# A transformer layer on eight cores: matrix preparation in another order, and the state sum and a rest in another order in two pairs

## The diff under test

First stage: column block 7 of spectrum blocks 2 and 3 is worked after all others, in bank 0. The second stage is issued by halves: the half y = 1 of part 3 comes before spectrum block 3, the others are interleaved anew. ScalarE's squares of the spectrum move behind other work, and the second half of the squares of the query weights moves from before the scaling of part 0 to after the copy of part 3; its result goes to nb[1], so that the half is not loaded a second time. The loads of the first units come after those of the query weights. In pairs 0 and 14 VectorE does the state sum of unit b after the mask and the rest of tq for unit b2 after the attention updates of unit a.

```diff
 # SyncE
-            sy.wait_ge(m_tu, 3); sy.wait_ge(m_tv, 3)
-            for g in range(2): sy_load(sy, g)
             sy.wait_ge(m_u, 8)
             sy.wait_ge(m_gq, 4)
             sy_wq(sy, 0, wqA, 0)
-            for g in range(2, 4): sy_load(sy, g)
             # ... sbias
+            for g in range(4): sy_load(sy, g)
             sy.wait_ge(m_qq, 4)
             sy_wq(sy, 1, wqA, 1)
...
-            sy.wait_ge(m_qq, 8)
-            sy_wq(sy, 2, wqA, 1)
             sy.wait_ge(m_v, 4)
-            sy_wq(sy, 3, wqB, 0)
+            sy_wq(sy, 2, wqB, 0)
 # TensorE
+            pe.wait_ge(m_ux, 8)
+            pe.wait_ge(m_uy, 8)
+            pe_second(pe, 0, 3, 1)
             for n in range(2):
-                for b in range(8):
+                for b in range(7):
...
-                    last = pe_first(pe, 3, n, b)
+                    last = pe_first(pe, 3, n, b, b)
                     if n:
                         last.then_inc(m_u, 1)
-            pe_second(pe, 0, 0)
-            pe_second(pe, 0, 1)
+            pe.wait_ge(m_ux, 9)
+            pe.wait_ge(m_uy, 9)
+            for s in range(2, 4):
+                for n in range(2):
+                    last = pe_first(pe, s, n, 7, 0)
+            last.then_inc(m_u, 1)
+            pe.wait_ge(m_uy, 15)
+            pe_second(pe, 0, 0, 1)
             pe.wait_ge(m_ux, 16)
             pe.wait_ge(m_uy, 16)
+            pe_second(pe, 0, 0, 0).then_inc(m_vx, 1)
+            pe_second(pe, 0, 1, 0)
...
-            pe_second(pe, 1, 0)
-            pe_second(pe, 0, 2)
-            pe_second(pe, 1, 1)
+            pe_second_rest(pe, 0)
+            pe_second(pe, 0, 1, 1).then_inc(m_vx, 1)
+            pe_second(pe, 0, 2, 0)
+            pe_second_rest(pe, 1)
+            pe_second(pe, 0, 2, 1).then_inc(m_vx, 1)
             pe.wait_ge(m_nv, 1)
-            pe_second(pe, 0, 3)
+            pe_second(pe, 0, 3, 0).then_inc(m_vx, 1)
+            pe_second_rest(pe, 2)
+            pe_second_rest(pe, 3)
             # ... product that sums gq 8 to 15
-            pe_second(pe, 1, 2)
-            pe_second(pe, 1, 3)
 # ScalarE, after the first stage
             sc_second(se, 0)
             sc_norm(se, 1, 0)
             sc_planes(se, 1, 0)
-            sc_second(se, 1)
+            sc_second_sine(se, 0)
             sc_norm(se, 1, 1)
+            sc_second(se, 1)
             sc_planes(se, 1, 1)
-            sc_second_sine(se, 0)
-            for j in range(2):
-                sc_square(se, 1, j)
             for n in range(2):
                 sc_ffn_weight(se, 0, n)
...
+            sc_second(se, 3)
+            sc_square(se, 1, 0)
+            sc_second_sine(se, 2)
+            for j in range(1, 4):
+                sc_square(se, 1, j)
 # VectorE, first stage
             ve_spectrum(ve, 2, 0)
+            ve_sums(ve, 3, 0)
             for i in range(4):
                 ve_first(ve, i)
             ve_spectrum(ve, 2, 1)
             for i in range(4, 8):
                 ve_first(ve, i)
-            ve_sums(ve, 3, 0)
             ve_sums(ve, 3, 1)
 # VectorE, a pair
                 ve_scores(ve, a, 1)
-                ve_state(ve, b)
+                if 0 < P < NP - 2:
+                    ve_state(ve, b)
...
                 else:                      # pairs 0 and 14
                     ve_mask(ve, b, 1)
-                    ve_rest(ve, 2, b2)
+                    ve_state(ve, b)
                     ve_scores(ve, b, 1)
                     # ... one ve_ffn
                     for half in range(2):
                         ve_att(ve, a, half)
+                    ve_rest(ve, 2, b2)
```

More of the change, by code:

```diff
@@ L125, in build_program @@
         m_sc = [sem("m_sc0"), sem("m_sc1")]
-        m_dq = [sem("m_dq%d" % i) for i in range(4)]
+        m_dq = [sem("m_dq%d" % i) for i in range(3)]
         m_qq = sem("m_qq")
@@ L354, in _ @@
                     sy_table(sy, 1)
[L355 to L358, removed]
             sy.wait_ge(m_u, 8)
@@ L361, in _ @@
             sy_wq(sy, 0, wqA, 0)
-            for g in range(2, 4):
-                sy_load(sy, g)
             sy.dma_start(sbias[:, :], d_bias.ap().unsqueeze(0).broadcast_to([128, D])
                          ).then_inc(m_dbias, 16)
+            sy.wait_ge(m_tu, 3)
+            sy.wait_ge(m_tv, 3)
+            for g in range(4):
+                sy_load(sy, g)
             sy.wait_ge(m_qq, 4)
@@ L499, in _ @@
             gp.wait_ge(m_exp, 2)
-            for g in range(4):
+            for g in range(2):
                 gp_rstd(gp, 1, g)
             gp_scales(gp, 0, 0.5)
+            for g in range(2, 4):
+                gp_rstd(gp, 1, g)
             gp.wait_ge(m_bh, 1)
@@ L508, in _ @@
             gp_scales(gp, 1, SPH / QC)
-            gp.wait_ge(m_my, 6)
+            gp.wait_ge(m_pv[1], 4)
             gp_bias(gp, 1, 2)
-            gp.wait_ge(m_pv[1], 4)
             gp_bias(gp, 1, 3)
@@ L570, in unit_bank, with pe_first, pe_second, pe_second_rest @@
             return ps_P[:, 0:512] if item == ("f", 1, 1, 1) else ps_D[UPOS[item] % 3]
-        def pe_first(pe, s, n, b):
+        def pe_first(pe, s, n, c, b):
             y, r0 = s // 2, 2 * n + BLOCKS[s] % 2
             c0 = 2048 * y + 512 * r0
[L575 to L593, removed]
+            pe.matmul(bank(b), tile128(gX[y], r0, c), tU[:, c0:c0 + 512],
+                      start=(s % 2 == 0 and n == 0), stop=False, skip_group_check=True)
+            return pe.matmul(bank(b), tile128(gY[y], r0, c), tV[:, c0:c0 + 512],
+                             start=False, stop=(s % 2 == 1 and n == 1), skip_group_check=True)
+        def pe_second(pe, x, at, y):
+            b = bank(2 * at + y)
+            for r in range(4 * y, 4 * y + 4):
+                a0 = 512 * r + 128 * at
+                pe.matmul(b, uX[x][:, a0:a0 + 128], tU[:, 512 * r:512 * (r + 1)],
+                          start=(x == 0 and r == 4 * y), stop=False, skip_group_check=True)
+                last = pe.matmul(b, uY[x][:, a0:a0 + 128], tV[:, 512 * r:512 * (r + 1)],
+                                 start=False, stop=(r == 4 * y + 3), skip_group_check=True)
+            return last
+        def pe_second_rest(pe, at):
+            pe.wait_ge(m_vc, at + 1)
+            pe_second(pe, 1, at, 0)
+            pe_second(pe, 1, at, 1).then_inc(m_v, 1)
         def pe_bank(pe, item):
@@ L747, in _ @@
                     for b in range(8):
-                        last = pe_first(pe, s, n, b)
+                        last = pe_first(pe, s, n, b, b)
                         if s and n:
@@ L756, in _ @@
                     pe.wait_ge(m_gy, 5 + n)
-                    for b in range(4 * q, 4 * q + 4):
+                    for b in range(4 * q, min(4 * q + 4, 7)):
                         if n == 0:
@@ L760, in _ @@
                             pe.wait_ge(m_uy, b + 1)
-                        pe_first(pe, 2, n, b)
+                        pe_first(pe, 2, n, b, b)
+            pe.wait_ge(m_ux, 8)
+            pe.wait_ge(m_uy, 8)
+            pe_second(pe, 0, 3, 1)
             for n in range(2):
-                for b in range(8):
+                for b in range(7):
                     if b % 4 == 0:
@@ L766, in _ @@
                         pe.wait_ge(m_gy, 7 + n + (n and b // 4))
-                    last = pe_first(pe, 3, n, b)
+                    last = pe_first(pe, 3, n, b, b)
                     if n:
                         last.then_inc(m_u, 1)
-            pe_second(pe, 0, 0)
-            pe_second(pe, 0, 1)
+            pe.wait_ge(m_ux, 9)
[6 more added lines that the diff above has]
+            pe_second(pe, 0, 0, 1)
             pe.wait_ge(m_ux, 16)
             pe.wait_ge(m_uy, 16)
+            pe_second(pe, 0, 0, 0).then_inc(m_vx, 1)
+            pe_second(pe, 0, 1, 0)
             pe.wait_ge(m_ones, 1)
             pe.wait_ge(m_gq, 8)
-            pe.matmul(ps_all[:, 3584:3592], s_ones[:, :], gq[:, 0:8], start=True,
+            pe.matmul(ps_all[:, 3072:3080], s_ones[:, :], gq[:, 0:8], start=True,
                       stop=True).then_inc(m_nm, 1)
-            pe_second(pe, 1, 0)
-            pe_second(pe, 0, 2)
-            pe_second(pe, 1, 1)
+            pe_second_rest(pe, 0)
[3 more added lines that the diff above has]
+            pe_second(pe, 0, 2, 1).then_inc(m_vx, 1)
             pe.wait_ge(m_nv, 1)
-            pe_second(pe, 0, 3)
+            pe_second(pe, 0, 3, 0).then_inc(m_vx, 1)
+            pe_second_rest(pe, 2)
+            pe_second_rest(pe, 3)
             pe.wait_ge(m_qq, 8)
-            pe.wait_ge(m_vt, 1)
-            pe.wait_ge(m_mf, 2)
-            pe.matmul(ps_all[:, 0:8], s_ones[:, :], gq[:, 8:16], start=True,
+            pe.wait_ge(m_vt, 2)
+            pe.matmul(ps_all[:, 1536:1544], s_ones[:, :], gq[:, 8:16], start=True,
                       stop=True).then_inc(m_nm, 1)
-            pe_second(pe, 1, 2)
-            pe_second(pe, 1, 3)
-            pe.wait_ge(m_nv, 2)
             pe.wait_ge(m_mx, 4)
@@ L796, in _ @@
                 for h in range(2):
```

(69 more changed lines are left out.)

## The program it belongs to

```python
x = hidden_states                                   # (8, 4096, 1024) float32
x = x + 0.5 * ffn(layernorm(x))
x = x + attn(layernorm(x))
x = x + 0.5 * ffn(layernorm(x))

def ffn(x):        # w is a sparse complex spectrum
    return real(ifft(fft(x) @ w)) + bias
def attn(x):       # 16 heads of 64, no softmax, causal
    q = heads(x @ queries_weight); k = v = heads(x)
    return merge(tril(q @ k.T) @ v)
```

## Baseline

| what | before |
|---|---|
| runs, us | 876.8, 1017.88, 875.62; median 876.8 |
| profiled execution's own time / its span, us | 876.61 / 875.1 |
| PE busy | 840.7 us, 96% |
| DVE busy | 748.7 us, 86% |
| ACT busy / POOL busy | 339.8 us, 39% / 259.6 us, 30% |
| chain that ended last | PE 81%, DVE 7%, issue 5%, ACT 4%, DMA 2% |
| transposition pT<-tk by DMA, issue to landing | 4.6 us, 65 of them |
| matmuls of the first stage | one each 0.23 us at the full clock, 128 in all |
| granted TensorE clock, 48 to 52 / 52 to 56 us | 0.93 / 0.64 |
| granted TensorE clock, 100 to 104 / 104 to 108 us | 0.83 / 0.74 |

### Profiler output for the unedited kernel

One profiled execution on the slowest core, in us unless ns is written; L12 is line 12 of the kernel. 1 busy time (PEld: TensorE's weight loads), 2 busy tenths in 40 slices (PEclk: granted clock), 3 DMA queues, 4 the chain that ended last, 5 costly groups with the idle time before them and its releaser, 6 DMA issues.

```text
span 875.1 us, 22398 instructions; the slowest of 8 cores (870.4 to 875.1 us)
## 1 busy us (share of the span) xinstructions
PE 840.7 (96%) x8427; PEld 544.5 (62%) x8427; DVE 748.7 (86%) x972; ACT 339.8 (39%) x397; POOL 259.6 (30%) x310
## 2 busy tenths in 40 slices
PE   0989899999999999999999999999999999999998
PEld 0767456766657585757566575857575665766754
DVE  5987999997979888888979799888889797989783
ACT  3967675623424242424224242424242342414220
POOL 0013504433323141423333141414233332322231
PEclk9999999999999999999999999999999999999999
DMA  8856684625546372644455463826444554532616
GB/s 273 285 148 142 214 168 104 111 56 93 126 98 146 73 170 58 137 98 108 112 92 127 98 146 73 170 63 133 97 107 112 92 127 98 98 73 47 124 50 145
DMA packets 214540, 104.82 MB, mean 120 GB/s; under 512 B 201249, under 2 KB 201633, under 8 KB 213537
## 3 DMA queue, kind: packets, MB, share of 16 engines
q1 hardware_dynamic: 214432, 103.37, 52.5%
q10 hardware_dynamic: 2, 0.02, 0.0%
HBM read 36.26 MB, written 16.78 MB: 61 GB/s over the span
## 4 chain that ended last, share of the span: by engine, by line
PE 81%; DVE 7%; issue 5%; ACT 4%; DMA 2%; POOL 1%; DVEq 0%; SPq 0%; ACTq 0%; POOLq 0%
PE ps_D L612 43%; PE ps_D L659 23%; PE ps_Q L732 4%; PE ps_P L681 3%; PE ps_S L696 2%; PE ps_Q L717 2%; PE ps_all L575 1%; PE ps_all L577 1%; DMA wst<-wf 1%; DVE bnst L1219 1%; PE ps_Q L681 1%; DVE R L1250 1%; DVE sc L1273 1%; PE ps_D L626 1%; DVE tk L1243 1%
## 5 line engine op out<-in xcount | busy, mean ns | idle before, releaser
L612 PE MATMUL ps_D<-wMX,pT 128*128 128x512 f16 x976 | 230.6, 379 | 0.4 <-DMA pT<-tk 0.3
L612 PE MATMUL ps_D<-wMY,pT 128*128 128x512 f16 x976 | 230.6, 379 | 0.0
L488 POOL TENSOR_TENSOR R<-R,sbias 128x1024 f32<-128x1024 f32 x64 | 151.8, 2371 | 204.0 <-DVE tk L1243 100.1
L612 PEld LDWEIGHTS ps_D<-wMY,pT 128*128 128x128 f16 x976 | 95.5, 98 | 115.1
L612 PEld LDWEIGHTS ps_D<-wMX,pT 128*128 128x128 f16 x976 | 91.2, 98 | 98.8 <-issue 1.5
L964 ACT ACTIVATE sp<-sc 128x1024 f16<-128x1024 f32 x64 | 67.6, 1057 | 207.4 <-DVE sc L1273 207.4
L659 PE MATMUL ps_D<-qT,wQX 128*128 128x256 f16 x1024 | 132.9, 273 | 0.0
L659 PE MATMUL ps_D<-qT,wQY 128*128 128x256 f16 x1024 | 132.7, 273 | 0.0
L457 POOL TENSOR_SCALAR rstd<-mv 128x1 f32<-128x1 f32 x94 | 33.4, 355 | 307.0 <-DVE mv L1225 304.3
L1219 DVE BATCH_NORM_STATS2 bnst<-R 128x6 f32<-128x512 f32 x188 | 119.6, 678 | 4.0 <-DVE R L1288 0.5
L1243 DVE SCALAR_TENSOR_TENSOR tk<-tk,nb 128x1024 f16<-128x1024 f16 x64 | 79.0, 1236 | 40.2 <-ACT tk L947 40.2
(11 more groups left out here) (122 smaller groups left out, 851.1 us busy)
## 6 DMA issues: line engine op xcount, KB each, us to landing
R<-x SPq DMA_DIRECT2D x32, 512.0 KB, 4.8
out<-R SPq DMA_DIRECT2D x31, 512.0 KB, 3.3
wst<-wf SPq DMA_DIRECT2D x7, 1024.0 KB, 18.9
wqA<-wq SPq DMA_DIRECT2D x12, 512.0 KB, 7.2
wqB<-wq SPq DMA_DIRECT2D x4, 512.0 KB, 7.6
pT<-tk SPq DMA_TRANSPOSE x65, 4.6
wst<-wf SPq DMA_DIRECT2D x2, 512.0 KB, 5.7
tst<-tab SPq DMA_DIRECT2D x2, 512.0 KB, 15.7
```

The lines of the kernel that those rows point to most:

```text
L488: gp.tensor_tensor(r[:, :], r[:, :], sbias[:, :], op=ALU.add).then_inc(m_b[k], 1)
L612: last = pe.matmul(out[:, :], t[:, 1024 * v + 128 * kb:1024 * v + 128 * kb + 128], w[:, 1024 * kb + 512 * h:1024 * kb + 512 * (h + 1)], st ...
```

## On the chip

New time over old: 1.0142, so slower.

The kernel after takes 887.75 us (median of 887.66, 887.75 and 889.84) against 875.64 us for the kernel before: 1.4% slower, ratio of the means 1.0142, 95% interval [1.0124, 1.016].

A forecast was written before the change was run, and what follows sets the result against it. The prediction took TensorE, busy 96% of the span, as the bound. From 876.8 us, the preparation's -5.5 and the pairs' +5 gave 876.3, lowered to 875.8 us; range 870.5 to 880.5 us, within 2% at 0.96.

The forecast's parts named there:

- The late transposition: Pair 0: transposition of the late rest of tq lands near 163.7 us, the query waits for it; net +2.7 us.
- strongest way to the other side: Both pairs: the query's wait lowers the clock and later squares delay the query weights; about 884 us, still within 2%.
- Pair 14: Same order as pair 0, with about 2.3 us of the same loss; both pairs together +5 us.
- The 1.28 us wait of the state product: Pair 0: this wait of TensorE goes, while the query waits for the transposition instead; net +2.7 us.
- The preparation: Stretch before the pairs: shorter TensorE waits for gY and wMY and a steadier clock give about -5.5 us.
- 2 from the clock: Preparation: some 2 us come back because the granted clock, 0.64 and 0.74 behind the two waits, stays up.
- The wait for gY: Preparation: TensorE's 3.3 us wait stands, but four more matmuls fit before it; 1.3 us taken off.
- that for wMY: Preparation: TensorE's 2.3 us wait for the last wMY goes, as wMY comes soon enough.
- the first stage: Preparation: deferred block 7 and the column half pulled ahead of block 3 take 1.3 us off the gY wait.
- the late squares: Preparation: squares of the second half of the query weights put late, half of a sum ready earlier; 2.3 us go.

## Looking back

### Why the prediction was wrong

The main cause of the outcome: in pairs 0 and 14 the rest of tq moved behind the attention updates, so its transposition lands 4 us after TensorE has run out of other work, and TensorE then restarts at 1.2 GHz. That move alone, made on the kernel before, gives 890.83 us, ratio 1.0154 [1.0131, 1.0177]; undone alone in the kernel after, it brings the ratio from 1.0142 back to 0.9993 [0.9976, 1.001]. The prediction was 875.8 us, 870.5 to 880.5; the kernel took 887.75 us.

- **The late transposition: mechanism and wait right, price too small.** The prediction said that the rest of tq would end near 159.4 us and its transposition land near 163.7; by its own rows TensorE's last other work would end at 159.7 (160.99 less the wait of 1.28), which makes a wait of 4.0 us. The wait measured 4.07 us. The time between two state products around it grew by 6.3 us in pair 0 and 7.0 in pair 14, where +2.7 and +2.3 were predicted. This is the step that failed: the half-speed stretch behind the wait was left out of the sum. The granted clock was 0.52 and 0.63 in the 8 us from 159 us on. When the wait was filled with unused matmuls the clock stayed at 1.00 and 2.6 and 3.1 us came back; the rest of the loss stayed. The prediction named just this clock effect as its strongest way to the other side, with 884 us, and left it out of the forecast. The kernel before had already shown it: behind its 3.0 us wait for gY the granted clock was 0.64, and the prediction even took 2 us from that. It was counted as a gain where an idle stretch went and not as a cost where a longer one came. The page "TensorE: Matmul & The Clock Gate" of the Trainium skill (Why this matters for your kernels) advises against idle gaps of TensorE between bursts of matmuls, since the clock then falls back to its low level; this case's trace agrees, with 0.52.
- **Pair 14.** Said to lose 2.3 us, it lost 7.0: a wait of 3.90 us and some 3 us by the clock. In pair 0 the new wait in part replaced an old one of the state product (1.28 us); in pair 14 nothing waited before, so the whole wait is a loss, and the prediction gave no working of its own for this pair.
- **The 1.28 us wait of the state product.** Said to go; 0.8 us of it stayed, since the scores ahead of the attention update still wait 0.66 us for ScalarE. In pair 0 that leaves 4.07 - 0.47 = 3.6 us from the waits, and the clock makes up the rest of the 6.3.
- **The preparation, said to give 5.5 us: 3.6 from two waits and 2 from the clock.** The wait for gY shrank from 3.0 to 1.0 us and that for wMY (2.3 us) went. But the new order has waits of its own, which the sum left out: 1.4 and 0.7 us for uY, and 1.1 us of the product that sums the squares of the query weights, which waits for the last of the squares that were put late. Between a core of the kernel before whose clock had fallen and one of the kernel after, TensorE's idle time in this stretch goes from 6.6 to 5.1 us only, while the state product of unit 0 starts 4.1 us earlier (117.8 instead of 121.9); the rest is the clock, which no longer falls. On two cores of the kernel before it had not fallen, and there this product started at 117.3 and 117.8 us, no later than with the new preparation (117.1 to 118.2 on cores that wait for no load). So the new preparation makes no core faster than the fastest of before.
- **The slowest core.** There the preparation gives nothing: with the preparation alone the ratio is 0.9991 [0.9969, 1.0012]. In two to five cores of each execution, and not always the same ones, ScalarE waits 1.0 to 5.0 us for the query weights, with their squares ahead of the last part of the spectrum. Before, the same wait of 2.3 us on one core cost TensorE 0.3 us, because a longer wait for gY stood ahead of it; once that had shrunk to 1.0, it passed through to TensorE one to one (4.3 us became 4.4). On some cores the load is also later than before: its last part landed at 49.6 to 53.0 us on the eight cores of the kernel before, and at 46.2 to 55.3 us with the new preparation; which of its moves does this was not tested. With those squares put behind, one run took 872.25 us, and four cores of its profiled execution 870.1 to 871.0.
- **Which part of the preparation carries it.** The prediction took 1.3 us for the first stage and 2.3 for the late squares. With the first stage put back as before and the squares left late, the kernel reached the first state product only at 121.9 to 124.8 us. The new first stage (the deferred block, the half pulled ahead, the earlier sum) is needed with the new order of the halves, which without it waited 2.1 us for the last uY. The wait for wMY was gone in that run too, and the stretch around it shorter by 1.3 to 3.4 us than before; what the squares give by themselves stays open.
- **The range.** The fall of the clock was in no term of the forecast's centre, and the upper bound of 880.5 us left out the 884 us that the prediction itself had worked out as possible.

The busy share of TensorE was no guide to any of this: 96% before and 95% after, with 843.4 us instead of 840.7, although 8.0 us of waits came in. In the preparation matmuls of 390 ns start every 0.23 us, so busy time overlaps itself, and at the low clock a matmul is busy for longer. The Trainium skill (Perfetto Trace Analysis, Identifying the Most-Contended Engine) says that the busy share of TensorE's matmuls is no good measure of how close a kernel is to its roofline, as they are pipelined; here the spacing of the starts and the waits told the story.

### What to carry to other kernels

When an operation that feeds a transposition is moved behind others, compare the time at which the consumer runs out of other work with the landing, and if a gap of some microseconds opens on TensorE, add the half-speed stretch behind it to the price: here waits of 3.8 to 4.4 us cost 4.7 to 7.2. Before a gain is put down to an order of instructions, compare cores whose clock behaved alike: here what looked like 4 us of shorter waits was for the most part a clock that no longer fell. The time is that of the slowest core; look at the list of all cores, and at what waits for a load ahead of work that others need. Put work that waits for a load behind the work that does not need it, in the list of the same engine.

### What the runs showed of the hardware

- On core 4 of the kernel after, two waits of 4.07 and 3.90 us were followed by work at the low clock level for about 6 us each (0.52 and 0.63, then 0.54 and 0.61, in slices of 4 us). The price differs from core to core: on core 7 of the same execution waits of 3.8 and 3.9 us lengthened the two stretches by 4.7 and 5.7 us instead of 6.3 and 7.0.
- Waits of 1.0 to 1.9 us left the clock at 1.00. Waits of 2.1 to 3.0 us did both. In the kernel before, the 3.0 us wait for gY left it at 1.00 on cores 0 and 6 and was followed by a fall on the other six; around the 2.3 us wait for wMY it fell on core 7 (0.83 and 0.74) and not on cores 4 and 5.
- The load of half the query weights, issued at 39.5 and 40.4 us on two cores of one execution, was not waited for at all on the first and for 4.3 us on the second; which cores wait changes from run to run.
